# Moving one small joining product to a later place in TensorE's order

## The edit

In the heads from the second on, `sum_y(h - 1, 1)` is no longer issued at step 3, ahead of `project_out(h - 1, 1 - par, 0, 1, h)`. It is issued at step 4, after the score of row tile 2 (`score(h, par, 5)`) and ahead of the projection `project(h + 1, 1 - par, 6)`. Nothing else changes.

```diff
                     if s in (2, 3, 4):
+                        if s == 4:
+                            sum_y(h - 1, 1)
                         if not last and (first and s < 4 or s > 2 and not first):
                             project(h + 1, 1 - par, 2 * s if first else 2 * s - 2)
...
                         if s < 4 and not first:
                             if s == 3 and tile is not None:
                                 pe.wait_ge(ffn_added, tile + 1)
-                            if s == 3:
-                                sum_y(h - 1, 1)
                             project_out(h - 1, 1 - par, 0, s - 2, h)
```

## The program it belongs to

```python
xn = _layernorm(x)
q, k = rmsnorm(xn @ Wq, q_rms_w), rmsnorm(xn @ Wk, k_rms_w)   # per head
v = xn @ Wv
scores = einsum('bthd,bshd->bhts', q, k) * scale + bias, causal
attn = softmax(scores)
y = rmsnorm(einsum('bhts,bshd->bhtd', attn, v), subln_w)
out = x + y @ Wproj + _L0_ffn_ref(xn, weight, weight_scale, input_scale)
```

## Baseline

| | |
|---|---|
| time, median of 3 runs (lowest to highest) | 524.94 us (524.57 to 524.97) |
| the profiled execution, its span | 525.56 us, 523.8 us |
| TensorE matmuls busy | 509.9 us (97%), 3,348 instructions |
| TensorE weight loads busy | 465.2 us (89%) |
| VectorE busy | 433.6 us (83%) |
| ScalarE busy | 377.3 us (72%) |
| GpSimd busy | 349.5 us (67%) |
| granted clock of TensorE | 1.0 |

### Its profile

One profiled execution on the slowest core, in us unless ns is written; L12 is line 12 of the kernel. 1 busy time (PEld: TensorE's weight loads), 2 busy tenths in 40 slices (PEclk: granted clock), 3 DMA queues, 4 the chain that ended last, 5 costly groups with the idle time before them and its releaser, 6 DMA issues. The chain is left out here.

```text
span 523.8 us, 11974 instructions
## 1 busy us (share of the span) xinstructions
PE 509.9 (97%) x3348; PEld 465.2 (89%) x3348; DVE 433.6 (83%) x1058; ACT 377.3 (72%) x887; POOL 349.5 (67%) x494
## 2 busy tenths in 40 slices
PE   8998999999999999999999999999999999999886
PEld 3987998999999899999989999998999999999775
DVE  5698789888888888888898888889888887988974
ACT  3778686787867768776776968678696767868650
POOL 5687885866858387783858658584885838667121
PEclk9999999999999999999999999999999999999999
DMA  5200101010010101001010000101000000000002
GB/s 155 71 2 12 31 1 41 3 41 1 2 41 0 40 0 40 1 0 40 0 40 0 19 21 0 40 0 40 0 12 28 0 10 0 11 1 1 3 0 81
DMA packets 18615, 10.84 MB, mean 21 GB/s; under 512 B 2208, under 2 KB 18592, under 8 KB 18592
## 3 DMA queue, kind: packets, MB, share of 16 engines
q1 hardware_dynamic: 17600, 10.49, 6.9%
q10 hardware_dynamic: 992, 0.07, 0.1%
HBM read 9.51 MB, written 1.05 MB: 20 GB/s over the span
## 5 line engine op out<-in xcount | busy, mean ns | idle before, releaser
L863 ACT ACTIVATE stage<-qkv_ps 128x384 f32<-128x384 f32 x116 | 57.2, 493 | 88.1 <-PE qkv_ps L551 88.1
L1110 DVE TENSOR_TENSOR pT_lo<-pT_ps,pT_hi 128x384 fp32r<-128x384 f32 (+2 forms) x192 | 100.8, 552 | 11.9 <-ACT pT_hi L891 11.7
L891 ACT ACTIVATE pT_hi<-pT_ps 128x384 fp32r<-128x384 f32 (+2 forms) x192 | 86.8, 486 | 28.8 <-PE pT_ps L634 28.7
L883 ACT ACTIVATE probs<-probs,neg_max 128x256 f32<-128x256 f32 (+7 forms) x128 | 99.1, 776 | 3.2 <-DVE neg_max L1101 2.3
L634 PE MATMUL pT_ps<-ident,probs 128*128 128x128 f32 x576 | 85.9, 276 | 3.9 <-ACT probs L883 2.6
L549 PE MATMUL qkv_ps<-w_hi,xT_hi 128*128 128x384 f32 x240 | 86.9, 362 | 0.0
L551 PE MATMUL qkv_ps<-w_hi,xT_lo 128*128 128x384 f32 x240 | 81.0, 337 | 0.0
L550 PE MATMUL qkv_ps<-w_lo,xT_hi 128*128 128x384 f32 x240 | 80.9, 337 | 0.0
L634 PEld LDWEIGHTS pT_ps<-ident,probs 128*128 128x128 f32 x576 | 66.3, 140 | 16.2 <-issue 5.6
L423 POOL TENSOR_TENSOR qk_r<-qk_ms,minus_half 128x4 f32<-128x4 f32 x64 | 65.0, 1016 | 16.3 <-DVE qk_ms L1077 13.7
L549 PE MATMUL yT_ps<-pT_hi,v_hi 128*128 128x256 f32 (+1 forms) x224 | 73.1, 326 | 0.4 <-DVE pT_lo L1110 0.4
(11 more groups left out here) (203 smaller groups left out, 1324.2 us busy)
## 6 DMA issues: line engine op xcount, KB each, us to landing
w_raw<-in_wq SPq DMA_DIRECT2D x16, 128.0 KB, 2.3
w_raw<-in_wk SPq DMA_DIRECT2D x16, 128.0 KB, 2.3
w_raw<-in_wv SPq DMA_DIRECT2D x16, 128.0 KB, 2.4
wp_raw<-in_wproj SPq DMA_DIRECT2D x16, 128.0 KB, 2.1
acc<-in_x SPq DMA_DIRECT2D x4, 256.0 KB, 4.9
out<-acc SPq DMA_DIRECT2D x8, 128.0 KB, 1.8
w<-in_ffn_w ACTq DMA_DIRECT2D x1, 64.0 KB, 5.3
q_col<-in_q_w ACTq DMA_DIRECT2D x1, 0.5 KB, 2.9
```

The costliest lines, as they stand in the source:

```text
L863: act.activation(stage_of(h, k // 2)[:, k % 2, :], qkv_bank(h, k)[:, 0:3 * D], ACT.Copy).then_inc(qkv_read, 1)
L883: act.activation(probs[:, s % 2, 0:(i + 1) * P], probs[:, s % 2, 0:(i + 1) * P], ACT.Exp, bias=neg_max[:, par, s:s + 1], scale=-1.0, accum ...
L891: act.activation(pT_hi[g][:, a:b, r * P:(r + 1) * P], pT_ps[(chunk0(h, s) + k) % 2][:, 0:(b - a) * P].rearrange("p (j t) -> p j t", t=P), ...
L1110: dve.tensor_tensor(pT_lo[g][:, a:b, r * P:(r + 1) * P], pT_ps[(chunk0(h, s) + k) % 2][:, 0:(b - a) * P].rearrange("p (j t) -> p j t", t=P ...
```

## A guess before measuring

TensorE, busy for 97% of the span, was taken to bound the kernel. Gains of 1.4 and 0.6 us less a cost of 0.7 us gave net 1.3 us, from 524.94 us to 523.6 us, range 522.5 to 524.9.

## On the chip

The edit hardly moved the run time (-0.18%).

The kernel after the change takes 524.46 us (median of 22 runs), the one before 525.83 us in as many runs. The ratio is 0.9982, with a 95% interval of 0.9973 to 0.9990: 0.9 us faster, between 0.5 and 1.4 us. (The two medians lie 1.4 us apart, at the far end of that interval.) The three runs of before that the prediction started from, at 524.94 us, lay at the low end of what more runs showed (524.57 to 526.92 us).

A forecast was written before the change was run, and what follows sets the result against it.

The forecast's parts named there:

- a change of order counts only by TensorE's small gaps: On TensorE, busy for 97% of the span: a change of order counts only by small gaps it closes or opens.
- the gap of 0.31 us: Before the product's weight load at the old place: its three further waits, passed one after another behind the late one.
- A gain of 0.2 us in each of 7 heads: At the old place, the out-projection starts nearer to the end of the feed-forward addition: 1.4 us gained in all.
- A gain of 0.08 us in each of the other 8 heads: At the old place, in heads where no idle is listed, gained without the product: 0.6 us in all.
- A cost of 0.05 us a head at the new place: The product's load fits the hole before the next projection but delays that projection's load a little: 0.7 us in all.
- VectorE stalls 0.35 us at its read of the product: In heads without a feed-forward tile, about 0.35 us, taken up by 0.34 us idle until ScalarE's squares.
- The way in which the change was to lose: VectorE's stall passes into masks and probability split that TensorE's transposes await: 0.3 us over 7 heads, for 526.2 us.
- The time, 523.6 us: Predicted time of the whole kernel after a net gain of 1.3 us, range 522.5 to 524.9 us.
- the outcome held likeliest: Whole kernel faster by over 0.2%, chance 0.53; within 0.2% had 0.36, slower by over 0.2% had 0.11.

## Looking back

### Why the prediction was right on the mechanism and wrong on its sizes

The main cause: in the six even heads of the loop (2, 4, ... 12) TensorE's in-order list held the waits of the moved product, with register work, behind the late wait for VectorE's addition of the feed-forward tile. They were long met (the last of the work that they wait for ended 0.41 us ahead of the addition's end in head 2 and 0.61 to 0.63 us in the other five), but were passed one by one after it: 0.32 us from its end to the product's weight load. Moving the product took them out from there, and the six heads became 0.19 us shorter each, 1.14 us of the 1.3 us by which the profiled span fell (523.8 to 522.5 us). With the product left in its place and only its waits, with their register work, put ahead of the late one the span was 522.5 us as well, and the kernel took 0.9985 of before; with the move in the heads with a feed-forward tile alone it took 0.9972, in the others alone 1.0003.

Point by point, what was predicted first:

- That a change of order counts only by TensorE's small gaps: right. TensorE's busy share stayed at 97%, and the periods of the six heads went from 186.38 to 185.24 us.
- That the gap of 0.31 us came from the product's waits behind the late one: right, and shown by the run that moved these waits alone, and by the one that made them twice there (two more instructions, 0.11 us more idle for each). The gap has no row of its own in the trace; it is put down to "issue". The Trainium skill, page "Perfetto Trace Analysis", section "Per-instruction lifecycle: what the profiler-reported window actually captures", says that the wait for a semaphore lies outside the reported window. By that the trace agrees: the gap shows as idle time with no instruction in it.
- A gain of 0.2 us in each of 7 heads, 1.4 us in all: the size per head was right (0.19 us), the count was not. One of the seven idles was in the last head, which has no feed-forward tile and gained nothing (31.9 us from its first-group product to the end, before and after). Heads 1 and 14 have a tile but kept their time to 0.03 us: the addition there was done before the projection's last weight load (68.31 us against 68.52 us in head 1, 469.44 against 469.65 in head 14). Six heads gave 1.14 us.
- A gain of 0.08 us in each of the other 8 heads, 0.6 us in all: this step failed. It took the product's pass at the old place for time of the kernel. Taking it out brings the out-projection forward (its second matmul starts 0.29 us after the projection's last one, before 0.40 us, in head 7), but the projection behind it waits for ScalarE's copy of the projection before. In head 7 its load started 0.06 us after that copy's end both before (254.60, 254.66) and after (254.02, 254.08), and in the other heads without a late addition it was 0.05 to 0.06 us too. All of it is given back there. With the move in the heads without a feed-forward tile alone the kernel took 525.92 us, 1.0003 of before. The same limit cuts the win in the even heads from about 0.3 us at the out-projection to 0.2 us.
- A cost of 0.05 us a head at the new place, 0.7 us in all, since the product would delay the projection's load: this failed too, the other way. The score's last matmul and the projection's second are 0.45 us apart with and without the product, so it cost nothing.
- That VectorE stalls 0.35 us at its read of the product, and that its idle time behind takes this up: right. The read waits 2.0 us over six heads, and the wait for ScalarE's squares is 2.1 us shorter. The way in which the change was to lose, that the stall would pass on to TensorE at 0.3 us in each of 7 heads, didn't come: with the move in the heads without a tile alone, six of them took 183.73 us, before 183.75.
- The time, 523.6 us: the net of 1.3 us agrees with the fall of the profiled span by luck, since a gain that didn't come (0.6 us, and 0.2 us for the seventh head) and a cost that didn't come (0.7 us) cancelled. Over 22 runs each the ratio says 0.9 us (0.5 to 1.4), or 0.18% less, where 0.26% was forecast; so the outcome held likeliest, faster by over 0.2%, is not what the ratio gives, though its interval, 0.10% to 0.27% less, doesn't exclude it. The 524.46 us measured lie 0.9 us above the forecast; part of that is the start, 524.94 us, where more runs gave 525.83 us.
- Executions of one kernel differ by up to 2 us. After the change, the four with a granted clock of 0.996 or 0.997 took 525.75 to 526.19 us and the eighteen at 0.998 to 1.0 took 524.15 to 525.06 us, so a good part of the spread goes with the clock that was granted. What sets that clock stays open.

### What to carry to other kernels

In an in-order list put the waits that are met early ahead of the one that comes last, so that nothing has to be passed behind it; this can be tried without moving any work. Before counting a small gap as time to be won, look for the next wait of the same engine: where another engine's result ends only 0.06 us ahead of that next instruction, as ScalarE's copy did in eight heads here, it takes the win back.

### What the runs showed of the hardware

- An instruction of TensorE's list that only waits for a semaphore that is long met isn't free behind a late wait: two more of them made the idle 0.22 us longer, 0.11 us for each, over six heads (1.9 to 3.2 us), and 0.16 us of it reached each head's period.
- The same waits cost nothing that could be measured where matmuls ahead of them were still under way. In head 7 the product's load had no idle before it at the old place, and with the waits in front of the late one (six heads 185.17 us) or behind the score (185.24 us) the periods are the same.
- A 128x32 product, with its own weight load of 0.19 us, passed without any measured loss of time where the next load had waited for another engine (0.45 us with and without it).
